# A cross-attention and FP4 feed-forward kernel: unused products in waits of its last steps, with new instruction orders on all five engines

## The chip, the cores and the metric

The kernel runs on 1 core of one Trainium2 chip. The metric is the device time of one execution in microseconds (us). The kernel before took 317.9 us, the median of 3 runs that lie between 317.29 and 318.16.

## What is computed

Eight batches of 256 rows and 256 columns, all float32. With `ln` for a layer norm without weights:

```
x = x + attention(ln(x), ctx, ctx) @ W_o        # 16 heads of 16 columns, softmax over 256 keys
z = ln(x)
h = silu(q(z) @ q(w_gate).T) * (q(z) @ q(w_up).T)   # 704 hidden columns
x = x + q(h) @ q(w_down).T
# q: blocks of 16 along the row; scale = max|block| / 6; every value is rounded
# to the grid 0, 0.5, 1, 1.5, 2, 3, 4, 6 times that scale
```

## The kernel before

**Work of one batch.** A batch is two tiles of 128 rows. The products of the feed-forward layer and the scores are made of float32r parts: an operand is split into a hi part (ScalarE copies it out of PSUM, `k_hi`, `z_hi`, `h_hi`) and a lo part (VectorE subtracts, `k_lo`, `z_lo`, `h_lo`), and TensorE multiplies the parts.

- Keys and queries are transposed (`k_transposes`, `q_transposes`, L1760), split, written to DRAM (`keep_k_hi` and others, L367) and read back as rows of `kT` and `qT` (`k_rows_hi`, L394; `q_rows_hi`, L400; `bias_rows`, L422), all from SyncE's queue.
- `scores` (L1779) makes one head at a time into one of two PSUM banks; VectorE's `maximum` (L1207) takes the row maxima. After eight heads the maxima go through a transpose (`max_transposes`, L1788), ScalarE and a transfer into `qT`, and `scores_less_max` (L1800) makes the scores again, transposed and less the maximum; ScalarE's `exp` (L778) follows.
- `values` (L1818) multiplies four heads at a time; `out_transposes` (L1831), VectorE's `invert` and `divide`, `att_transposes` (L1842) and `project` (L1855) end the attention, and `add_attention` (L1241) adds it to x.
- `statistics2`, `variance2`, `rstd2_of` and `normalize_z` make z. The quantizer is a round trip: VectorE finds block maxima, scales and inverses (`largest` L1257, `scale` L1262, `inverse` L1267, `negated` L1272); GpSimd multiplies (`by_scale` L574; `z_by`, `h_by` call it); ScalarE takes magnitudes (L799); VectorE rounds (`plus` L1278, `minus` L1283); GpSimd multiplies back (`times_scale` L580; `z_times`, `h_times`). Then TensorE transposes (`z_transposes`, `h_transposes` L1905).
- `gate_up` (L1891) makes three chunks for each of two tiles (256, 256 and 192 columns of gate and as many of up, six products each). ScalarE's `tanh` (L830) and `up_out` (L840), VectorE's `gated` (L1328) and GpSimd's `times_up` (L594) make h. `down` (L1920, eighteen products) and VectorE's `add_down` (L1340) end the batch; `store` (L428) writes a tile.

**Order.** Each engine's program is written out by hand as `first_steps`, one `step` that is run four times (steps 4 to 7), and `last_steps`. In a step `at[k]` is the batch in stage k, so up to six batches are under way. The engines meet only in semaphores; an instruction that waits holds back all behind it on its engine. PSUM has four rings of two banks (scores, scoresT, mix, ffn). The lists `SCORES_FIRST` to `FFN_LAST` (L44 to L78) give the order in which uses go through a ring, so each use waits until the one two before it in the list is done. The weights are quantized in `first_steps` as well.

In the last batch z is quantized in two halves (`z_last(0)`, `z_last(1)`, transposed by `z_last_transposes`, L1864), and h in two column parts for each tile (`h_last(t, 0)` with 512 columns, `h_last(t, 1)` with 192).

**Unused products** are already there at the start: `warm(k)` issues four products of 128 x 512 into an ffn bank that nothing reads.

```
def warm(k):
    wide = ident_r[:, :].unsqueeze(1).to_broadcast([P, 4, P])
    for i in range(4):
        nc.tensor.matmul(GR.banks[k % 2][:, :], ident_r[:, :], wide, start=True, stop=True)
```

**What TensorE runs after batch 7's scores, before the change** (batch, tile, chunk):

```
... h_T(5,0,0)  slm(7,15)  values(7,2)  h_T(5,0,1)  values(7,3)  z_T(6)  out_T(7,0)  down(5,0)  out_T(7,1)
gate(6,0,0)  att_T(7)  gate(6,0,1)  project(7)  gate(6,0,2)  h_T(5,1,0..1)  gate(6,1,0..2)  down(5,1)
h_T(6,0,0..1)  z_last_T(0)  down(6,0)  gate(7,0,0..2)  h_T(6,1,0..1)  z_last_T(1)  gate(7,1,0..2)
down(6,1)  h_T(7,0,0..1)  down(7,0)  h_T(7,1,0..1)  down(7,1)
```

## Time and profile before

| | |
|---|---|
| median of 3 runs | 317.9 us |
| profiled execution, whole | 317.47 us |
| its span, first to last instruction | 315.6 us |
| busy: TensorE, VectorE, ScalarE, GpSimd | 285.4, 268.3, 179.9, 157.4 us |
| mean granted TensorE clock | 0.989 |

The profile is of one execution. PE is TensorE, PEld its weight loads, DVE VectorE, ACT ScalarE, POOL GpSimd, SP SyncE; L1891 is a line of the kernel. A row of a timeline reads: start, duration, engine, line, operation, tile written and tiles read, count, and in brackets how long the engine idled before it and what ended that. Matmuls overlap: their durations are longer than the distance from one to the next.

### The profile page before, as it was taken

The page shows a single profiled execution, that of the slowest core. Times are in us where ns is not written, and L with a number is a line of the kernel's source. Part 1 is how long each engine was busy: PE and PEld are TensorE (multiplying, and loading weights), DVE is VectorE, ACT ScalarE, POOL GpSimd, SP SyncE. Part 2 cuts the span into 40 slices and gives each one's busy share as a digit, 9 for nine tenths or more (in the row PEclk, how much of TensorE's full clock was granted, in tenths as well). Part 3 has the DMA queues.
Part 4 walks back from the last instruction along what each step waited for, and adds up shares of the span by engine and source line. Part 5 has one row for each costly group of instructions (what it writes and reads, how often), then busy time and mean ns, then how long its engine had stood idle before and what let it go on. Part 6 is the DMA issues. An engine that isn't in the chain of part 4 may idle for free.

```text
span 315.6 us, 6227 instructions
## 1 busy us (share of the span) xinstructions
PE 285.4 (90%) x2100; PEld 232.9 (74%) x2100; DVE 268.3 (85%) x628; ACT 179.9 (57%) x385; POOL 157.4 (50%) x186
## 2 busy tenths in 40 slices
PE   6787899899999999999999999999999999669864
PEld 5566667677786898788879887796687769358664
DVE  7978899999689999999999999788796566976872
ACT  9830488568449464857585667555545673423521
POOL 8718422433245447644662656256414654674670
PEclk9999999999999999999999999999999999998979
DMA  7999712637406900790097017400000000000000
GB/s 237 344 249 265 214 45 78 163 106 201 100 4 188 219 20 0 228 199 18 2 281 158 3 46 214 99 19 2 2 20 2 3 33 17 3 17 17 1 19 33
DMA packets 31311, 30.51 MB, mean 97 GB/s; under 512 B 2336, under 2 KB 31016, under 8 KB 31280
## 3 DMA queue, kind: packets, MB, share of 16 engines
q1 hardware_dynamic: 30992, 29.85, 35.0%
q8 instruction: 17, 0.28, 0.4%
q10 hardware_dynamic: 288, 0.26, 0.3%
q14 instruction: 14, 0.11, 0.1%
HBM read 19.34 MB, written 10.50 MB: 95 GB/s over the span
## 4 chain that ended last, share of the span: by engine, by line
PE 60%; DVE 18%; ACT 6%; issue 4%; DMA 4%; POOL 3%; SPq 3%; ACTq 0%; DVEq 0%; POOLq 0%
PE ffn_bank L1891 15%; PE ffn_bank L1920 9%; PE scores_bank L1779 8%; PE mix_bank L1818 8%; PE scoresT_bank L1800 8%; DVE neg_max L1207 6%; PE mix_bank L1855 3%; PE ffn_bank L1905 2%; PE mix_bank L1760 2%; PE mix_bank L1831 2%; DVE h_small L1257 2%; DMA qT<-query_terms 1%; DVE hT_lo L1335 1%; DMA kT<-bias_rows 1%; SPq L400 1%
## 5 line engine op out<-in xcount | busy, mean ns | idle before, releaser
L778 ACT ACTIVATE probs<-scoresT_bank 128x512 f32<-128x512 f32 x128 | 74.3, 600 | 33.9 <-PE scoresT_bank L1800 32.4
L1207 DVE TENSOR_REDUCE neg_max<-scores_bank 128x2 f32<-128x512 f32 x128 | 85.2, 682 | 7.5 <-PE scores_bank L1779 6.9
L1779 PE MATMUL scores_bank<-kT,qT 98*128 98x256 f32 x256 | 54.0, 306 | 6.7 <-DVE neg_max L1207 3.2
L1800 PE MATMUL scoresT_bank<-qT,kT 100*128 100x256 f32 x256 | 53.0, 299 | 2.0 <-ACT probs L778 2.0
L1779 PEld LDWEIGHTS scores_bank<-kT,qT 98*128 98x128 f32 x256 | 38.8, 189 | 18.7 <-DVE neg_max L1207 8.4
L594 POOL TENSOR_TENSOR h<-h,h_abs 128x256 f32<-128x256 f32 (+1 forms) x48 | 38.1, 798 | 24.3 <-DVE h L1328 24.0
L1800 PEld LDWEIGHTS scoresT_bank<-qT,kT 100*128 100x128 f32 x256 | 39.0, 190 | 8.4 <-ACT probs L778 4.4
L1891 PE MATMUL ffn_bank<-wgu_hi,zT_hi 128*128 128x512 f32 (+1 forms) x96 | 38.0, 395 | 4.1 <-DVE h L1328 1.6
L580 POOL TENSOR_TENSOR h<-h,h_small 128x704 f32<-128x704 f32 (+2 forms) x18 | 22.7, 1262 | 33.3 <-DVE h L1283 33.3
L574 POOL TENSOR_TENSOR h<-h,h_small 128x704 f32<-128x704 f32 (+2 forms) x18 | 22.6, 1256 | 31.5 <-DVE h_small L1267 20.2
L1891 PE MATMUL ffn_bank<-wgu_lo,zT_hi 128*128 128x512 f32 (+1 forms) x96 | 36.0, 376 | 0.0
L1891 PE MATMUL ffn_bank<-wgu_hi,zT_lo 128*128 128x512 f32 (+1 forms) x96 | 36.0, 375 | 0.0
L1818 PE MATMUL mix_bank<-probs,v_aug 128*32 128x256 f32 x512 | 34.1, 385 | 0.5 <-issue 0.4
L1920 PE MATMUL ffn_bank<-wdT_hi,hT_hi 128*128 128x256 f32 x96 | 29.1, 303 | 2.5 <-DVE hT_lo L1335 2.2
L830 ACT ACTIVATE h<-ffn_bank 128x256 f32<-128x256 f32 (+1 forms) x48 | 17.4, 362 | 23.9 <-PE ffn_bank L1891 23.4
L1920 PE MATMUL ffn_bank<-wdT_lo,hT_hi 128*128 128x256 f32 x96 | 28.4, 296 | 0.0
L1920 PE MATMUL ffn_bank<-wdT_hi,hT_lo 128*128 128x256 f32 x96 | 28.3, 295 | 0.0
L851 ACT ACTIVATE hT_hi<-ffn_bank 128x512 fp32r<-128x512 f32 (+1 forms) x32 | 15.6, 490 | 22.3 <-PE ffn_bank L1905 21.7
L1328 DVE SCALAR_TENSOR_TENSOR h<-h,ffn_bank 128x256 f32<-128x256 f32 (+1 forms) x48 | 18.8, 391 | 10.4 <-ACT h_abs L840 10.2
L1891 PEld LDWEIGHTS ffn_bank<-wgu_hi,zT_hi 128*128 128x128 f32 x96 | 18.1, 188 | 8.8 <-DVE h L1328 2.4
L1767 PE MATMUL ffn_bank<-ident_r 128*128 128x512 f32 x80 | 22.2, 428 | 2.5 <-ACT ident_r L722 2.5
L1920 PEld LDWEIGHTS ffn_bank<-wdT_hi,hT_hi 128*128 128x128 f32 x96 | 19.6, 204 | 3.6 <-DVE hT_lo L1335 2.6
(108 smaller groups left out, 599.1 us busy)
## 6 DMA issues: line engine op xcount, KB each, us to landing
kT<-key_terms SPq DMA_DIRECT2D x24, 256.0 KB
qT<-query_terms SPq DMA_DIRECT2D x48, 128.0 KB, 4.0
x_all<-in_x SPq DMA_DIRECT2D x8, 256.0 KB, 4.2
ctx_in<-in_ctx SPq DMA_DIRECT2D x8, 256.0 KB, 3.5
key_terms<-k_hi SPq DMA_DIRECT2D x8, 256.0 KB, 2.8
query_terms<-q_hi SPq DMA_DIRECT2D x8, 256.0 KB, 2.2
query_terms<-q_lo SPq DMA_DIRECT2D x8, 256.0 KB, 3.5
key_terms<-k_lo SPq DMA_DIRECT2D x8, 256.0 KB, 2.9
```

Source lines behind the costliest of these rows:

```text
L574: nc.gpsimd.tensor_tensor(by_block(q.x), by_block(q.x), spread(q.small[:, NORM, 0:q.n], q.n), ALU.mult).then_inc(q.normalized, 1)
L580: nc.gpsimd.tensor_tensor(by_block(q.x), by_block(q.x), spread(q.small[:, NEGSCALE, 0:q.n], q.n), ALU.mult).then_inc(q.quantized, 1)
L594: nc.gpsimd.tensor_tensor(h[:, t, n:n + width], h[:, t, n:n + width], h_abs[:, t, n:n + width], ALU.mult).then_inc(s_h[t], 1)
L778: nc.scalar.activation(probs[:, hd % PROBS, :, :].rearrange("p t i -> p (t i)"), bank[:, :], ACT.Exp).then_inc(free, 1)
L1207: nc.vector.tensor_reduce(neg_max[:, :, hd], bank[:, :].rearrange("p (t j) -> p t j", j=S), AX.X, ALU.max, negate=True).then_inc(free, 1)
L1328: nc.vector.scalar_tensor_tensor(part, part, 1.0, bank[:, 0:width], ALU.add, ALU.mult).then_inc(free, 1)
L1767: nc.tensor.matmul(GR.banks[k % 2][:, :], ident_r[:, :], wide, start=True, stop=True)
L1779: mm = nc.tensor.matmul(bank[:, t * S:(t + 1) * S], qT[b.odd][0:K_MAX, hd, t * P:(t + 1) * P], kT[b.odd][0:K_MAX, hd // 2, :], start=True, ...
L1800: mm = nc.tensor.matmul(bank[:, t * S:(t + 1) * S], kT[b.odd][0:K_EXP, hd // 2, t * P:(t + 1) * P], qT[b.odd][0:K_EXP, hd, :], start=True, ...
L1818: mm = nc.tensor.matmul(bank[32 * j:32 * j + 32, 0:S], v_aug[b.odd][:, kt, hd, :], probs[:, hd % PROBS, kt, :], start=(kt == 0), stop=(kt ...
L1891: mm = nc.tensor.matmul(bank[:, 0:2 * width], zT[i][:, kc, t * P:(t + 1) * P], wgu[j][:, kc, 2 * n:2 * n + 2 * width], start=(k == 0), sto ...
L1920: mm = nc.tensor.matmul(bank[:, 0:D], hT[i][:, c, :], wdT[j][:, c, :], start=(k == 0), stop=(k == len(terms) - 1))
```

## The change

1. TensorE gets `fill(n)`, n products of 128 x 512 into a bank of the scoresT ring that nothing reads any more:

```diff
+            def fill(n):
+                wide = ident_r[:, :].unsqueeze(1).to_broadcast([P, 4, P])
+                for _ in range(n):
+                    nc.tensor.matmul(TR.banks[0][:, :], ident_r[:, :], wide, start=True, stop=True)
```

2. It stands at thirteen places of TensorE's `last_steps`, 46 products in all, and the order around them is new:

```diff
+                values(of[7], 2)
+                for hd in range(14, 16):
+                    scores_less_max(of[7], hd)
                 down(of[4], 1)
...
+                values(of[7], 3)
                 h_transposes(of[5], 0, 0)
...
+                out_transposes(of[7], 0)
                 h_transposes(of[5], 0, 1)
...
+                out_transposes(of[7], 1)
+                fill(2)
                 z_transposes(of[6])
...
                 down(of[5], 0)
...
+                att_transposes(of[7])
                 gate_up(of[6], 0, 0)
...
+                for i in range(0, 2):
+                    project(of[7], i)
                 gate_up(of[6], 0, 1)
...
+                h_transposes(of[5], 1, 0)
+                fill(2)
                 gate_up(of[6], 0, 2)
...
+                h_transposes(of[5], 1, 1)
+                fill(6)
+                for i in range(0, 2):
                     gate_up(of[6], 1, i)
+                fill(2)
                 down(of[5], 1)
+                gate_up(of[6], 1, 2)
+                fill(2)
                 for i in range(0, 2):
                     h_transposes(of[6], 0, i)
+                fill(10)
                 z_last_transposes(0)
                 down(of[6], 0)
...
+                for i in range(0, 2):
                     gate_up(of[7], 0, i)
...
                 z_last_transposes(1)
...
+                gate_up(of[7], 0, 2)
+                h_transposes(of[6], 1, 0)
+                fill(4)
+                h_transposes(of[6], 1, 1)
+                fill(2)
+                for i in range(0, 2):
                     gate_up(of[7], 1, i)
+                fill(4)
+                gate_up(of[7], 1, 2)
                 down(of[6], 1)
...
+                h_transposes(of[7], 0, 0)
+                fill(4)
+                h_transposes(of[7], 0, 1)
+                fill(4)
                 down(of[7], 0)
+                fill(2)
                 for i in range(0, 2):
                     h_transposes(of[7], 1, i)
+                fill(2)
                 down(of[7], 1)
```

3. `first_steps`, `step` and `last_steps` of all five engines are reordered, and the ring lists with them. The operations are the same. What the prediction speaks of:

- SyncE, start: `mask_load`, `x_load(1)` and `load_ctx(0)` go ahead of the gate weights. `keep_k_lo(0)`, `bias_keep` and `keep_q_lo(0)` all go ahead of the row loads of batch 0 (before, `k_rows_hi` to `q_rows_lo` were issued with other transfers in between).
- ScalarE, start: `ones_k(1)` goes behind `q_hi(1)`. VectorE, start: `statistics1(1)` and `k_lo(0)` go ahead of the first weight reduction `w_largest(0)`, which goes, with `mask_bias`, ahead of `q_lo(0)`.
- The step is cut at another place: `scores_less_max` of heads 0 to 4, `scores` of heads 13 to 15, `values(3)`, `z_transposes`, `out_transposes`, `h_transposes(0, 1)`, `down(0)` and `gate_up(0, 0)` now stand in the step before, and so do GpSimd's `z_by` and `times_up(1, 0)`. `load_ctx` goes from the head of SyncE's step to behind the row loads and `store(0)`.
- In ScalarE's step `tanh(1, 1)` comes after `exp(15)`. In VectorE's step `negated`, `plus(h)`, `plus(z)`, `minus(h)` and `minus(z)` stand between `maximum(9)` and `maximum(10)`.
- GpSimd, end of the program:

```diff
+                by_scale(z_last(0))
+                by_scale(z_last(1))
                 h_by(of[6], 0)
                 times_up(of[6], 1, 0)
                 h_times(of[6], 0)
-                times_up(of[6], 1, 1)
-                by_scale(z_last(0))
-                by_scale(z_last(1))
-                times_up(of[6], 1, 2)
+                for i in range(1, 3):
+                    times_up(of[6], 1, i)
                 times_scale(z_last(0))
                 h_by(of[6], 1)
+                times_scale(z_last(1))
                 h_times(of[6], 1)
```

- VectorE, end of the program: `add_down(of[6], 0)` goes from behind `plus` and `minus` of batch 6's second tile to ahead of them, and of batch 7's first tile the wide part `h_last(0, 0)` is quantized ahead of the narrow `h_last(0, 1)`.

## Rows read from the trace of the kernel before

**Rows 1.** The page, its span and the granted clock in 40 slices.

```profile
span 315.6 us, 6227 instructions
...
PEclk9999999999999999999999999999999999998979
```

**Rows 2.** Busy time by stretches (stretch, length, engines' busy us, clock, DMA).

```profile
24.40:40.00 15.60, 13.50 (x76) 10.67 (x77) 13.56 (x26) 4.53 (x7) 9.57 (x8) 1.00 0.82 234
...
100.00:200.00 100.00, 98.98 (x815) 83.75 (x814) 95.22 (x229) 64.32 (x149) 53.14 (x64) 1.00 0.49 122
...
268.00:308.00 40.00, 30.01 (x157) 23.99 (x156) 31.54 (x79) 14.47 (x38) 25.67 (x31) 0.91 0.03 11
```

**Rows 3.** VectorE's timeline at the start.

```profile
6.46 1.75 DVE L1257 TENSOR_REDUCE w_small<-w_raw 128x96 f32<-128x1536 f32 x1 [0.28 <-DMA w_raw<-in_L_ffn_w_gate]
...
11.74 0.68 DVE L1196 TENSOR_TENSOR q_lo<-mix_bank,q_hi 128x512 fp32r<-128x512 f32 x1
```

**Rows 4.** The chain that ended last, at the start (start, us, what).

```profile
15.45 0.60 SPq L400
...
19.19 0.55 SPq L400
...
19.79 4.48 DMA qT<-query_terms
```

**Rows 5.** The chain that ended last, at the end.

```profile
245.40 1.38 PE ffn_bank L1891 x6
...
250.97 2.15 PE ffn_bank L1920 x18
...
255.75 0.44 PE ffn_bank L1905 x4
...
304.72 3.67 PE ffn_bank L1920 x18
...
310.62 2.39 PE ffn_bank L1920 x18
```

**Rows 6.** TensorE's timeline at the start, unused products.

```profile
2.48 6.13 PE L1767 MATMUL ffn_bank<-ident_r 128*128 128x512 f32 x16 [2.48 <-ACT ident_r L722]
...
16.13 6.62 PE L1767 MATMUL ffn_bank<-ident_r 128*128 128x512 f32 x28
```

**Rows 7.** TensorE's timeline at the end.

```profile
254.04 0.99 PE L1800 MATMUL scoresT_bank<-qT,kT 100*128 100x256 f32 x4 [0.45 <-ACT probs L778]
255.25 0.50 PE L1800 MATMUL scoresT_bank<-qT,kT 100*128 100x256 f32 x2 [0.21 <-ACT probs L778]
...
257.73 1.07 PE L1818 MATMUL mix_bank<-probs,v_aug 128*32 128x256 f32 x16
...
265.69 1.89 PE L1855 MATMUL mix_bank<-wo,attT 128*128 128x256 f32 x8
...
283.30 0.44 PE L1864 MATMUL mix_bank<-ident,z 128*128 128x128 f32 x2 [2.55 <-POOL z L580]
...
291.27 0.34 PE L1891 MATMUL ffn_bank<-wgu_hi,zT_lo 128*128 128x384 f32 x1
...
294.58 0.50 PE L1891 MATMUL ffn_bank<-wgu_hi,zT_hi 128*128 128x512 f32 x1 [0.93 <-DVE zT_lo L1319]
```

**Rows 8.** GpSimd's timeline at the end.

```profile
265.32 1.31 POOL L594 TENSOR_TENSOR h<-h,h_abs 128x256 f32<-128x256 f32 x1 [2.66 <-DVE h L1328]
...
268.81 0.73 POOL L594 TENSOR_TENSOR h<-h,h_abs 128x256 f32<-128x256 f32 x1
...
277.43 1.40 POOL L580 TENSOR_TENSOR h<-h,h_small 128x704 f32<-128x704 f32 x1
```

**Rows 9.** VectorE's timeline at the end.

```profile
288.42 0.41 DVE L1340 TENSOR_TENSOR x_all<-x_all,ffn_bank 128x256 f32<-128x256 f32 x1
...
296.72 0.36 DVE L1283 SCALAR_TENSOR_TENSOR h<-h_abs,h 128x192 f32<-128x192 f32 x1
...
305.59 1.10 DVE L1283 SCALAR_TENSOR_TENSOR h<-h_abs,h 128x192 f32<-128x192 f32 x1
```

More of the change, by code:

```diff
@@ L1515, in step @@
+                run(q_lo, at[0])
+                run(of_z(scale), at[3])
+                run(maximum, at[1], 7)
+                run(add_down, at[5], 1)
+                run(gated, at[4], 1, 0)
+                run(maxima_hi, at[1], 0)
                 run(of_z(inverse), at[3])
                 run(of_z(negated), at[3])
-                run(of_h(negated), at[4], 0)
+                run(maxima_lo, at[1], 0)
+                for hd in range(8, 10):
+                    run(maximum, at[1], hd)
                 if s == 4:
@@ L1519, in step @@
                     w_lo(2, 2)
[L1520 to L1522 removed]
+                run(of_h(negated), at[4], 0)
                 run(of_h(plus), at[4], 0)
@@ new lines, in last_steps @@
+                z_lo(of[5])
+                of_h(inverse)(of[4], 1)
+                invert(of[6], 0)
+                divide(of[6], 0)
+                maximum(of[7], 12)
+                of_h(negated)(of[4], 1)
+                invert(of[6], 1)
+                add_down(of[4], 0)
+                divide(of[6], 1)
+                of_h(plus)(of[4], 1)
+                maximum(of[7], 13)
+                of_h(minus)(of[4], 1)
+                for i in range(0, 2):
+                    gated(of[5], 0, i)
@@ new lines, in step @@
+                run(scores, at[1], 13)
+                run(h_transposes, at[4], 0, 1)
+                for hd in range(1, 3):
+                    run(scores_less_max, at[1], hd)
+                run(z_transposes, at[3])
+                run(scores, at[1], 14)
+                run(scores, at[1], 15)
+                run(out_transposes, at[2], 0)
+                run(down, at[4], 0)
+                run(scores_less_max, at[1], 3)
+                run(out_transposes, at[2], 1)
+                run(scores_less_max, at[1], 4)
```

1282 lines of the change are left out of this document (614 added, 668 removed).

## The prediction

> **What bounds the kernel now.** I read the page's first two parts, then the busy time by stretches, then the chain that ended last, then the timelines of its head and its tail. The profiled execution took 317.47 us, 1.87 more than its span of 315.6 [rows 1], and 0.43 under the median of 317.9. The sum below is made against 317.47, and 0.43 is added at the end.
>
> Three stages have three limits [rows 2]. In the head (to 40 us) the first scores wait for a chain of transfers, and after that VectorE sets the pace with the maxima. From 100 to 200 us TensorE is busy 98.98 of 100 us and VectorE 95.22: TensorE bounds, VectorE has 4.78 us per 100 in hand. From 268 us on nothing is full: TensorE 30.01 of 40, VectorE 31.54, GpSimd 25.67. There one batch after the other goes from gate and up products over ScalarE, VectorE, GpSimd and back, and the length of that round is the time. The granted clock is full except in the tail, where it is 0.91 over those 40 us [rows 1, 2].
>
> **The change, part by part. Head.** New orders on all queues. SyncE no longer puts the gate weights ahead of the second x and the first context, ScalarE makes one block of ones later, so the keys' hi part comes earlier; but VectorE's first weight reduction (1.75 us) now goes ahead of q_lo of batch 0, which ends at 12.42 now [rows 3]. So q_lo ends at 14.2 at the latest. SyncE has put its wait for it ahead of all row loads: ten issues of up to 0.60 us stand behind it and end at about 20.2. Now the loads that land last are two issues from 19.19 on, to 20.4, and the first of them takes 4.48 us to land [rows 4]. The first scores start at 24.4 either way. I take 0; at best the 2.04 us that VectorE idles in 24.4 to 40 [rows 2] go, at worst SyncE ends 1 us later.
>
> **Steady steps.** The loop is cut at another place: five exponent heads, the first gate product, z's transposes and the last values now stand in the step before. The products are the same, so TensorE's sum is. On SyncE load_ctx moves behind six row loads and a store, some 9 us later; its reader, k_transposes, stands 18 us of products behind, so that is covered; without cover it would be a stall of one landing, some 4.5 us [rows 4]. On GpSimd z_by and one times_up move a step ahead: it is busy 53.14 of 100 [rows 2], free of cost as long as VectorE's minus is in time. I take 0 for the stage; below it can gain TensorE's 1.02 us per 100, above it loses what VectorE waits beyond 4.78.
>
> **Tail, by checkpoints of TensorE.** Prices: a gate product of six matmuls about 1.40 us (for the narrow third, 384 of 512 columns, three quarters of it, 1.05), a down product 2.15, four transposes 0.44 and two 0.22 [rows 5]; a fill product 0.236 at full clock, by 28 of them in 6.62 us [rows 6]. The change adds 46 fills, 10.9 us, all after batch 7's out_transposes. TensorE's idle time in 268 to 308 alone is 9.99 [rows 2], so they fit about as a whole; each block costs only what it overhangs.
>
> (a) The projection of batch 7 starts at 265.69 [rows 7]. Six h transposes of batch 5 (0.66) move from ahead of the last values to behind, so those start at 257.07 instead of 257.73. Behind them then stand, 1.00 for themselves, 0.44 + 0.44 + 0.22 + 0.44 of transposes, two fills 0.47, z 0.44, down 2.15, att 0.44, one gate 1.40 (now two): 264.5. Gain 1.2 us. In the old order TensorE also waits for exponents here, 0.45 and 0.21 [rows 7], where now gate products stand; I leave that for the range.
>
> (b) z of batch 7, first half, is transposed at 283.30 [rows 7], as its scaling on GpSimd stood behind the whole of batch 6's first half. Now it is scaled right after it is normalized, and its last step follows h_times(6,0), which ends at 278.83 as before [rows 8] since the same three GpSimd operations stand ahead. TensorE then goes, after 0.1 for the hand-over: six h transposes 0.66, fill(10) 2.36, z. That is 281.95: gain 1.35. The fill costs here: z itself is ready about 1 us earlier, so ten are some four too many.
>
> (c) The third gate product of batch 7's first half ends at 291.61 [rows 7]. The second of the three now waits for VectorE to run add_down of batch 6, which stands behind a plus and a minus and comes at 288.42 [rows 9], some 4 us after z; the new order has add_down ahead of both. So the products run on: 281.95 + 0.22 + 2.15 + 1.40 + 1.40 + 0.22 + 1.05 = 288.4. Gain 3.2.
>
> (d) From there to the next gate product took 2.97 us (to 294.58) [rows 7]; kept. Then two gates 2.80, fill(4) 0.94, narrow gate 1.05, down 2.15, transposes 0.44, fill(4) 0.94, 0.22, fill(4) 0.94: the down product of batch 7's first half at 300.85 instead of 304.72 [rows 5]. If the round over the other engines keeps its length of 13.11 instead, 301.5. I take the products, because the wait they replace was on VectorE's order (the narrow part was done ahead of the wide one, now behind). Gain 3.9.
>
> (e) That down product takes 3.67 us, the last one 2.39 [rows 5]: TensorE had idled before it, the slice of the page shows a clock of 7 tenths [rows 1], and so part of these products ran at 1.2 instead of 2.4 GHz. The fills are meant to stand in that idle time; I take 2.15. Then fill(2) 0.47, which overhangs, and the old 2.23 to the last product (310.62): 305.7. Gain 4.9, which the end keeps, as the store behind it is the same.
>
> Against that stands what the walk does not hold. A minus over 192 columns took 1.10 us in one place and 0.36 in another [rows 9], a times_up 1.31 and 0.73 [rows 8]: the long ones lie beside an operation of the other engine, GpSimd or VectorE. The new order packs both closer; I allow one of each, 0.74 + 0.58 = 1.3 us. So 4.9 - 1.3 = 3.6, and 317.47 - 3.6 + 0.43 = **314.3 us**.
>
> The Trainium skill, SBUF — State Buffer, section "Who interferes with whom", says of these pairs that a VectorE instruction with two SBUF inputs and a GpSimd instruction that reads SBUF exclude each other for the whole instruction, so the later one waits it out. By that rule the longer rows are the normal case wherever both engines have work, and the sum would be that of the third rival rather than the allowance above; the trace bears it out for some pairs and not for others.
>
> **The rivals.** *VectorE becomes the bound of the steady steps.* In the new step its second-half gated product waits for a tanh that ScalarE runs behind the last exponent, and plus, plus, minus, minus of h and z stand in one row between two maxima. Up to 4.78 us of waiting per 100 cost nothing; beyond that each is time, over 1.8 such stretches (80 to 260). With 8 us instead, 3.2 x 1.8 = 5.8 us: 320.1. For it speaks how full VectorE is, against it that the two score banks let TensorE run two heads ahead. Slower.
>
> *The tail grows no shorter, because fills are in the way at the low clock.* The first 16 warm-up products took 6.13 us, 0.383 each [rows 6]. At that price 26 fills that I have on the path cost 3.8 us more: 318.1. It decides from one clock fall ahead of fill(10) on; TensorE is denser there than before, which speaks against it.
>
> *VectorE and GpSimd block each other through the tail.* Between the projection and the last minus I count some ten places where a plus or minus meets a GpSimd operation of the other half. Half of the longer excess, 0.37, plus half of the other, 0.29, say 0.33 at ten: 3.3 us, of which 1.3 is in the sum; with as much again where it also holds up the next maximum, 1.0, the rest is 3.0: 317.3. No difference that can be measured.
>
> *The fills do nothing for the clock.* Then (e) loses its 1.5: 315.8, still faster, by the orders alone.
>
> *All goes well.* No blocking (1.3), the two waits for exponents gone (0.66), VectorE's idle time in the head gone (2.04): 314.3 - 4.0 = 310.3.
>
> **How the numbers follow.** A measurement of this kernel can tell about 0.3% from no change, 0.95 us. Forecast 0.40, all well 0.14, fills without effect on the clock 0.10: faster 0.64. Blocking 0.08 and fills in the way 0.06: same 0.14. VectorE as the bound 0.22: slower. The predicted time is the forecast's. The range goes from 309.5, a little under the best case, as far as 319.5, inside the slower rival, and leaves out more than half of that rival's chance and little else; the two ends of (d) and the head's 1 us lie within it. The three faster cases by themselves span 309.5 to 316.9.
>
> **What would show it.** Right: the last projection starts about 1 us earlier in its distance from the last values; z's first transposes come at once behind the ten fills; no wait for add_down between the first two gate products of batch 7; both last down products near 2.2 us, with the clock at 1.0 throughout; a tail from the last values to the end shorter by 3 to 5 us. Wrong: TensorE under 97 of 100 us in the middle, with waits for maxima or for gated products of VectorE; first scores later than 25.5 us; a fill block that ends after its successor's semaphore by more than 1.5 us; or a half-clock stretch that has only moved.

## The result and the profile after

The changed kernel took 304.38 us (median of 4 runs, 303.45 to 305.59), the kernel before in the same series 317.60 (median of 4, 316.95 to 318.16): 0.9595 of it, 95% interval 0.9568 to 0.9621. In another series (r16 below) it was 305.44 against 318.31, 0.9603 (0.9566 to 0.9639). So 13 us came off where 3.6 were forecast, and 304.4 lies under the forecast's low end of 309.5. The ratios, and the times of r1 below, leave out runs that were disturbed, with a longer time and mostly a lower clock than the others; of r1 these are two of four (310.55 and 311.05 us at a mean clock of 0.966 and 0.972, the other two at 0.98), so that r1 rests on two runs.

The page of the kernel after, where [rows 1] answers to the first and the last line:

```profile
span 303.7 us, 6319 instructions
...
PE 289.1 (95%) x2146; PEld 240.4 (79%) x2146; DVE 269.4 (89%) x628; ACT 180.7 (59%) x385; POOL 158.3 (52%) x186
...
DVE  6898799999989999899989998989989787778882
...
PEclk9998799999999999999999999999999999999999
```

The tail's clock is full; a dip in the start is new. The same instructions kept VectorE busy 269.4 us and GpSimd 158.3, where it was 268.3 and 157.4 before.

Its busy time by stretches, with the columns of [rows 2] (the third stretch ends earlier, as the program does):

```profile
24.40:40.00 15.60, 12.31 (x55) 10.02 (x56) 12.40 (x27) 2.94 (x4) 8.14 (x7) 0.78 0.65 199
100.00:200.00 100.00, 99.61 (x833) 85.58 (x833) 95.47 (x234) 64.47 (x150) 54.58 (x64) 1.00 0.45 119
268.00:296.00 28.00, 26.71 (x157) 22.51 (x157) 23.38 (x53) 10.20 (x27) 17.06 (x20) 1.00 0.06 20
```

From 100 to 200 us nothing much is gained: 0.63 us of TensorE, and VectorE stays where it was. The gain is in a stretch that [rows 2] leave out, the first part of the last steps, which ends with the last values of batch 7. The same view of the kernel before, for its repeated steps and for that part:

```profile
100.00:195.00 95.00, 94.53 (x778) 80.43 (x776) 90.72 (x221) 60.89 (x142) 51.54 (x63) 1.00 0.45 118
195.00:258.00 63.00, 59.19 (x460) 47.58 (x463) 48.59 (x114) 36.97 (x87) 30.73 (x35) 1.00 0.13 31
```

and of the kernel after, for the last part alone:

```profile
188.00:248.00 60.00, 59.91 (x500) 51.00 (x502) 52.85 (x121) 40.97 (x96) 33.27 (x37) 1.00 0.19 47
```

Before, VectorE is busy 48.59 of 63 us there, 77%, after 95% in the steps ahead, and TensorE 94%: neither bounds. TensorE's share hides more than it shows. A matmul's record is longer than its distance to the next (0.39 us at a distance of 0.23 for a gate product of 512 columns), so a short wait disappears in it; the count shows it, 460 matmuls in 63 us against 500 in 60.

The chain that ended last, the row of instructions of which each released the next, says who sets the pace there. Some pieces of it in the kernel before (start, us, what):

```profile
208.71 0.93 PE mix_bank L1855 x4
...
209.66 0.42 DVE x_all L1241
...
210.42 0.80 DVE h_small L1257
...
213.52 0.69 POOL rstd L551
...
214.54 1.40 POOL h L574
...
216.65 0.59 ACT probs L778
...
217.28 0.50 PE scoresT_bank L1800 x2
```

It leaves TensorE behind the projection of batch 5 and comes back 7.6 us later, by way of VectorE, GpSimd and ScalarE; five more detours, over VectorE or ScalarE, follow to 258 us. In the kernel after the chain of the same part goes from product to product on TensorE alone:

```profile
204.18 1.78 PE mix_bank L1859 x8
205.96 0.24 PE scores_bank L1783 x2
206.19 0.24 PE scoresT_bank L1804 x2
206.43 0.23 PE scores_bank L1783 x2
206.67 1.06 PE ffn_bank L1895 x6
207.73 0.24 PE scoresT_bank L1804 x2
```

TensorE's checkpoints after, in its timeline, answering to [rows 7] and to the last two of [rows 5]:

```profile
247.70 1.07 PE L1822 MATMUL mix_bank<-probs,v_aug 128*32 128x256 f32 x16
...
273.82 0.38 PE L1868 MATMUL mix_bank<-ident,z 128*128 128x128 f32 x2
...
280.37 0.34 PE L1895 MATMUL ffn_bank<-wgu_hi,zT_lo 128*128 128x384 f32 x1
```

and in the chain:

```profile
293.66 2.38 PE ffn_bank L1924 x18
...
298.77 2.40 PE ffn_bank L1924 x18
```

The last values come 10.03 us earlier (257.73), the last down product 11.85 (310.62). So 10.0 of the gain are made before the tail begins, and 1.8 in it. 0.66 of the 10.0 is work that was only moved, six transposes that now stand behind the last values.

**A measure for the experiments.** Each product is counted at the distance at which its like follow each other when nothing waits (0.2325 us for 512 columns, 0.119 for 256, 0.0625 for a product of values; unused ones at nothing): 240.1 us in every kernel here. The time that goes by beyond it is lost. The table has it, from each kernel's TensorE timeline, until 72 us of this work are done (the start), from 144 to 216 (M) and from 216 on (the tail), and the time from the start of the last values to that of the last down. The last values come at about 203 us of the work, so M holds the last steps ahead of them and some 13 us of work behind. Up to the last values alone, from 144, about 9.2 us are lost in before, r2, r5 and r7, about 1.4 to 2.8 where all steps up to them are in the new order or all but the first, and about 3.5 in r4 and r6. From 72 to 144 it is 2.0 to 2.2 in all of them except r12, with 3.1.

```
                                     start   M     tail   values to down   time, median
before                               42.8   11.7   16.3   52.89   317.6
after                                41.2    4.9   12.7   51.07   304.4
r16 after, once more                 40.8    6.3   12.7   51.08   305.4
r1  after, no unused products        40.3    5.3   14.3   52.43   306.2
r2  before, then after's tail        44.0   13.4   12.7   51.07   316.5
r3  after, then before's tail        41.8    5.6   16.4   54.84   309.0
r4  before, then after's last steps  44.8    7.0   12.6   51.05   310.3
r5  after's start, then before       44.4   11.9   14.6   51.56   318.3
r6  before with after's middle       45.5    7.0   16.3   54.79   312.8
r7  before + unused products         42.6   12.5   16.1   53.65   318.3
r8  before, one move                 44.8   11.2   17.2   53.80   317.7
r9  before's start, then after       41.6    5.4   12.6   51.08   307.3
r10 after + products in the start    38.6    5.6   12.7   51.05   303.8
r13 before, four moves               42.3   12.1   15.0   52.03   316.8
r14 before, six moves                43.2   14.9   15.7   53.08   320.1
r15 before, five moves               43.7   14.7   15.0   52.48   320.0
```

### The profile page after: what moved, and what is told of

It is laid out like the page before. It is cut to its first block, busy times and chain, and to the rows that moved or that the text cites. A ratio compares the mean times of both kernels' runs of the same rounds, so it can differ in the third digit from the quotient of the medians.

```text
span 303.7 us, 6319 instructions
## 1 busy us (share of the span) xinstructions
PE 289.1 (95%) x2146; PEld 240.4 (79%) x2146; DVE 269.4 (89%) x628; ACT 180.7 (59%) x385; POOL 158.3 (52%) x186
## 4 chain that ended last, share of the span: by engine, by line
PE 69%; DVE 17%; issue 4%; ACT 4%; DMA 3%; SPq 2%; POOL 0%; DVEq 0%; ACTq 0%
PE ffn_bank L1895 18%; PE ffn_bank L1924 11%; PE scores_bank L1783 8%; PE mix_bank L1822 8%; PE scoresT_bank L1804 8%; DVE neg_max L1200 6%; PE mix_bank L1859 4%; PE ffn_bank L1909 3%; PE scoresT_bank L1765 2%; PE mix_bank L1758 2%; DMA kT<-key_terms 2%; PE mix_bank L1835 2%; DVE w_raw L1276 2%; DMA query_terms<-q_hi 1%; ACT qT L728 1%
## 5 line engine op out<-in xcount | busy, mean ns | idle before, releaser
L1783 PE MATMUL scores_bank<-kT,qT 98*128 98x256 f32 x256 | 56.9, 311 | 4.1 <-DVE neg_max L1200 2.0
L1783 PEld LDWEIGHTS scores_bank<-kT,qT 98*128 98x128 f32 x256 | 40.8, 196 | 13.6 <-DVE neg_max L1200 5.9
L1804 PE MATMUL scoresT_bank<-qT,kT 100*128 100x256 f32 x256 | 50.8, 297 | 0.6 <-ACT probs L773 0.4
L592 POOL TENSOR_TENSOR h<-h,h_abs 128x256 f32<-128x256 f32 (+1 forms) x48 | 36.5, 769 | 22.6 <-DVE h L1321 22.5
L1895 PE MATMUL ffn_bank<-wgu_hi,zT_hi 128*128 128x512 f32 (+1 forms) x96 | 37.1, 386 | 0.4 <-DVE h L1321 0.4
L578 POOL TENSOR_TENSOR h<-h,h_small 128x704 f32<-128x704 f32 (+2 forms) x18 | 24.6, 1366 | 23.7 <-DVE h L1276 23.7
L572 POOL TENSOR_TENSOR h<-h,h_small 128x704 f32<-128x704 f32 (+2 forms) x18 | 22.6, 1259 | 25.2 <-DVE h_small L1260 22.2
L1924 PE MATMUL ffn_bank<-wdT_hi,hT_hi 128*128 128x256 f32 x96 | 27.9, 290 | 1.5 <-DVE hT_lo L1328 0.7
L1924 PE MATMUL ffn_bank<-wdT_lo,hT_hi 128*128 128x256 f32 x96 | 27.1, 282 | 0.0
L1924 PE MATMUL ffn_bank<-wdT_hi,hT_lo 128*128 128x256 f32 x96 | 27.1, 282 | 0.0
L1822 PEld LDWEIGHTS mix_bank<-probs,v_aug 128*32 128x32 f32 x512 | 14.1, 109 | 11.8 <-issue 3.9
L549 POOL TENSOR_TENSOR rstd<-var,neg_half 128x2 f32<-128x2 f32 x16 | 11.1, 694 | 19.3 <-DVE neg_mean L1158 19.2
```

Source lines behind the costliest of these rows:

```text
L572: nc.gpsimd.tensor_tensor(by_block(q.x), by_block(q.x), spread(q.small[:, NORM, 0:q.n], q.n), ALU.mult).then_inc(q.normalized, 1)
L578: nc.gpsimd.tensor_tensor(by_block(q.x), by_block(q.x), spread(q.small[:, NEGSCALE, 0:q.n], q.n), ALU.mult).then_inc(q.quantized, 1)
L592: nc.gpsimd.tensor_tensor(h[:, t, n:n + width], h[:, t, n:n + width], h_abs[:, t, n:n + width], ALU.mult).then_inc(s_h[t], 1)
L1783: mm = nc.tensor.matmul(bank[:, t * S:(t + 1) * S], qT[b.odd][0:K_MAX, hd, t * P:(t + 1) * P], kT[b.odd][0:K_MAX, hd // 2, :], start=True, ...
L1804: mm = nc.tensor.matmul(bank[:, t * S:(t + 1) * S], kT[b.odd][0:K_EXP, hd // 2, t * P:(t + 1) * P], qT[b.odd][0:K_EXP, hd, :], start=True, ...
L1822: mm = nc.tensor.matmul(bank[32 * j:32 * j + 32, 0:S], v_aug[b.odd][:, kt, hd, :], probs[:, hd % PROBS, kt, :], start=(kt == 0), stop=(kt ...
```

## The experiments

**Which part of the change carries the gain.** In r2 to r6 and r9 each engine's program is one list of calls. Up to a meeting point it follows one kernel, and all calls that are then left follow the other's order. Of each list the diff shows TensorE's where they meet, and the other four are cut at the same work.

r1, the change without its 46 unused products:

```diff
                 out_transposes(of[7], 1)
-                fill(2)
                 z_transposes(of[6])
...
-                fill(10)
                 z_last_transposes(0)
```

> The changed kernel with its 46 unused products left out, all orders as they are. Theory 1 (the new orders of the last steps ahead of the last values give most of the 13.2 us): only the lower clock of the tail comes back, 1 to 3 us, 305.4 to 307.4 us. Theory 2 (the unused products and the clock give most): 310 us or more. Theory 3 (the way the loop is cut, what state the repeated step hands to the last steps, gives most): as theory 1, 305.4 to 307.4.

306.2 us (305.73 and 306.69). By these two runs the products are worth 0.8 to 1.8 us, 1.36 in the way from last values to last down. Theory 2 falls, and r2 says the same from the other side: nearly all of the gain is there without them.

r2, the kernel before with the tail of the changed one:

```diff
                 values(of[7], 3)
-                z_transposes(of[6])
                 out_transposes(of[7], 0)
-                down(of[5], 0)
                 out_transposes(of[7], 1)
-                gate_up(of[6], 0, 0)
+                fill(2)
+                z_transposes(of[6])
+                down(of[5], 0)
                 att_transposes(of[7])
```

> The kernel before on all engines until the last values of batch 7 (TensorE), their last exp (ScalarE) and what stands beside these on the other engines; from there the order of the changed kernel with its 46 unused products. Theory 1: only the tail's share, 2 to 3.5 us off, 314.1 to 315.6 us. Theory 2: most of the gain, 308 us or less. Theory 3: as theory 1.

316.53 us, 0.9979 of before (0.9940 to 1.0017). That is 1.2 us off, less than Theory 1 had, and not told apart from nothing. The new tail is there in full (51.07, 1.8 less than before). The last values come 1.13 us later than in before (258.86), and the start, where the two programs are the same, accounts for it (44.0 against 42.8). The tail is no place of 10 us.

r3, the mirror:

```diff
                 values(of[7], 3)
                 h_transposes(of[5], 0, 0)
-                out_transposes(of[7], 0)
                 h_transposes(of[5], 0, 1)
-                out_transposes(of[7], 1)
-                fill(2)
                 z_transposes(of[6])
+                out_transposes(of[7], 0)
                 down(of[5], 0)
```

> The mirror of it: the changed kernel on all engines until the last values of batch 7, from there the order of the kernel before, without unused products. Theory 1: 8 to 10 us of the gain stay, 306.5 to 309 us. Theory 2: 314 us or more. Theory 3: as theory 1.

308.97 us, 0.9735 (0.9663 to 0.9807): 8.8 us of the gain stand without the new tail, as Theories 1 and 3 have it, and not Theory 2. The four runs are two pairs, 307.06 and 307.34 us at a mean clock of 0.98, 310.61 and 310.72 at 0.967. The profile is of the second kind: the first down products of batches 6 and 7 take 3.54 and 3.66 us from their start to the next product, where 2.2 is usual. So in the old tail, without unused products, the clock falls more in some runs than in others, and what the products are worth is not one number.

r4, the kernel before through its repeated steps, then the last steps of the changed one:

```diff
                 h_transposes(of[3], 0, 0)
-                scores_less_max(of[6], 0)
-                h_transposes(of[3], 0, 1)
                 values(of[5], 3)
+                scores_less_max(of[6], 0)
                 scores(of[6], 13)
+                h_transposes(of[3], 0, 1)
                 scores_less_max(of[6], 1)
```

> The kernel before on all engines through its first steps and its four repeated steps, and after them the order of the changed kernel for all that is left, with its unused products. Theory 1: about 7.7 us of the part ahead of the last values and 2 to 3.5 of the tail come off, 305.5 to 309 us. Theory 2: the same. Theory 3 (the loop's new cut gives it): only the tail, 314 to 316 us.

310.30 us, 0.9774 (0.9724 to 0.9824), 1.3 over the expected 309. The new order of the last steps gives 7.4 us behind the old loop, so Theory 3 falls as well. 5 to 6 us to the changed kernel are left; 3.6 to 4.0 of them are in the start by these profiles (44.8 against 41.2 and 40.8), though the same start took 42.8 in before.

r6, only the middle: the last steps up to the last values in the new order, the tail that of before. At its beginning the diff is that of r4, at its end:

```diff
                 values(of[7], 3)
+                h_transposes(of[5], 0, 0)
+                h_transposes(of[5], 0, 1)
                 z_transposes(of[6])
                 out_transposes(of[7], 0)
```

> The kernel before, with only the part of its last steps between the end of the repeated steps and the last values of batch 7 in the order of the changed kernel (TensorE, VectorE, ScalarE, GpSimd); the start, the repeated steps and the tail are of the kernel before, no unused products. Theory 1: about 6.8 us come off in this stretch and up to 2 are lost again where the orders meet, 311 to 313.5 us. Rival (the tail's orders and products carry the gain, the middle's only together with them): 316 us or more.

312.78 us, 0.9847 (0.9784 to 0.9911), in the range of Theory 1. With start and tail as before, 5.1 us come off, and M falls from 11.7 to 7.0. The way from the last values on is 1.9 us longer than in before (54.79 against 52.89).

r5 and r9, the start:

```diff
                 gate_up(of[1], 0, 0)
                 gate_up(of[1], 0, 1)
+                max_transposes(of[3], 1)
                 att_transposes(of[2])
                 scores_less_max(of[3], 5)
                 scores(of[4], 0)
-                gate_up(of[1], 0, 2)
```

> The changed kernel's order on all engines through its first steps and its first repeated step (the one with the last weights' transposes), and after them the order of the kernel before for all that is left; no unused products. Theory 1 (three pieces: start and first repeated step, last steps ahead of the last values, tail): the start's share alone, 2 to 3.5 us off, 314.2 to 315.7 us, up to 1 more where the two orders meet; product time lost until three tenths of the work are done near 41 us, against 43 to 45 in the profiles that begin as the kernel before. Rival (the profiles' difference in the start is scatter between executions): 317 to 318 us.

318.26 us, 0.9998 (0.9955 to 1.0041), a miss for Theory 1. Until 48 us of the products the profile has lost 39.7, as little as the changed kernel (40.4), and between 56 and 72 it loses 4.4, where the two orders meet; before loses 1.1 there. This run settles nothing about the start. r9 lets the orders meet one step earlier, behind the first steps, and the other way round:

```diff
                 scores(of[2], 12)
+                values(of[1], 3)
                 scores_less_max(of[2], 0)
                 scores_less_max(of[2], 1)
-                values(of[1], 3)
                 z_transposes(of[0])
-                scores_less_max(of[2], 2)
                 scores(of[2], 13)
```

> The kernel before on all engines through its first steps alone, and after them the order of the changed kernel for all that is left, its unused products included. The profiles that begin as the kernel before lose 5.9 to 6.3 us of product time while work 24 to 56 is done, those that begin as the changed one 2.9 to 3.6. Theory 1 (the start is a piece of its own, worth 2 to 3 us): 306.4 to 308 us. Rival (the start's lead is made up or given back in the repeated steps; all of the gain is in the last steps): 304 to 305 us. A third way (what is lost where two orders meet is as large as the pieces): 309 us or more.

307.29 us, 0.9686 (0.9631 to 0.9742): 1.9 to 2.9 us over the changed kernel, as Theory 1 has it. The times carry this more than the profiles. Ten that begin as the kernel before lose 43.8 us on the mean by 72 us of work, the five that begin as the changed one 41.1 (r5 and r10 left out, r11 and r12 below taken in), a difference of 2.8. But r9's own profile, not among the ten, loses 41.6, and profiles of one and the same start lie up to 3.9 apart (41.6 to 45.5).

The pieces measured alone, 5.1 (r6), 1.2 (r2) and 1.9 to 2.9 (r9), make 8.2 to 9.2 of the 13 us. The rest goes to no single piece: it is lost where orders meet, or stands only when the pieces are together; no run here separates these.

**Unused products elsewhere.** r7 puts 46 of them into the tail of before, with nothing moved:

```diff
                 gate_up(of[7], 0, 2)
+                fill(4)
                 h_transposes(of[6], 1, 0)
+                fill(2)
                 h_transposes(of[6], 1, 1)
...
                 h_transposes(of[6], 0, 1)
+                fill(10)
                 z_last_transposes(0)
```

> The kernel before with 46 unused products put into the waits of its tail, nothing else moved. Theory 1 (they act on the clock alone): 1 to 2 us off, 315.7 to 316.7 us, granted clock 0.99 or more, the first down product of the last batch near 2.4 us in place of 3.67. Theory 2 (they are the change's main gain): 312 us or less. Rival (put into the way): 318 us or more.

318.30 us, 1.0021 (0.9992 to 1.0051): the rival's time, though the clock did what Theory 1 said. It rose to 0.995, and the first down product of batch 7 came to 2.4 us; the time stayed. TensorE's timeline shows one block in the way:

```profile
292.24 0.34 PE L2328 MATMUL ffn_bank<-wgu_hi,zT_lo 128*128 128x384 f32 x1
292.41 1.09 PE L2198 MATMUL scoresT_bank<-ident_r 128*128 128x512 f32 x4
293.34 0.60 PE L2342 MATMUL ffn_bank<-ident,h 128*128 128x128 f32 x4
...
295.94 0.50 PE L2328 MATMUL ffn_bank<-wgu_hi,zT_hi 128*128 128x512 f32 x1 [1.10 <-DVE zT_lo L1563]
```

The four unused products hold back h's transposes: 1.10 us from the start of the gate's last matmul to theirs, 0.64 before with the wait for VectorE in it. z's transposes stand behind, and then the gate product waits 1.10 us for VectorE (0.93 before [rows 7]). What the clock gives, the round over the other engines takes.

r10 puts eleven more into the start of the changed kernel, where warm-up products and scores run at half clock:

```diff
                 warm(17)
+                fill(4)
                 scores(of[0], 0)
                 scores(of[0], 1)
+                fill(2)
                 scores(of[0], 2)
```

> The changed kernel with 11 more unused products in the waits of its first scores (four ahead of the first, two ahead of the third, two ahead of the ninth, one ahead of the eleventh, the first transposes of the maxima and the twelfth), where its granted clock falls to 0.5 at 28 to 32 and 36 to 38 us. If TensorE at half speed bounds that stretch: clock 0.95 or more there, 1 to 2.5 us off, 302 to 303.4 us. Rival (VectorE's maxima and weight rows bound it): the clock rises and the time stays, 304.4 us. The other side (products put in the way): 305 us or more.

303.79 us, 0.9567 (0.9522 to 0.9612). That is 0.59 and 1.65 us under the two medians of the changed kernel, and the intervals of the ratios overlap: between the two forecasts, the fastest version here, but not told apart from the changed one. Two stretches of the changed kernel's start, then the same of r10:

```profile
26.00:30.00 4.00, 3.33 (x13) 2.76 (x14) 3.00 (x5) 0.00 (x0) 4.00 (x4) 0.76 0.58 178
...
34.00:38.00 4.00, 3.42 (x17) 3.05 (x18) 3.32 (x10) 0.37 (x1) 1.79 (x3) 0.61 0.48 143
```

```profile
26.00:30.00 4.00, 3.60 (x21) 2.73 (x20) 3.52 (x8) 0.00 (x0) 3.17 (x3) 1.00 0.70 220
...
34.00:38.00 4.00, 3.83 (x27) 3.07 (x27) 4.00 (x12) 2.10 (x4) 1.79 (x3) 1.00 0.57 187
```

The clock is full and TensorE gets more done. VectorE is then busy 4.00 of 4 us in the second stretch: next to bound.

**How the waits of the middle come about.** r8 moves one instruction of before:

```diff
                 up_out(of[4], 1, 0)
-                h_mag(of[4], 0)
                 exp(of[6], 9)
                 h_hi(of[3], 1, 1)
                 exp(of[6], 10)
+                h_mag(of[4], 0)
                 exp(of[6], 11)
```

> The kernel before with one instruction moved: on ScalarE the magnitudes of h of batch 4's first half (0.79 us, which waits 0.68 us for GpSimd at 215.96) go behind three later exps. Theory 1, local form (a ScalarE instruction that waits for another engine holds back exps that TensorE waits for): the wait of 0.47 us and the one of 0.40 ahead of the scores at 217.28 go, and by the end 0.3 to 1 us is left of it, 316.7 to 317.4 us. Rival (behind the wait the next one is as late, the stretch is bound by VectorE's chain): the waits appear one or two instructions later and nothing is left, 317.7 us.

317.71 us, 0.9992 (0.9955 to 1.0029): the rival's time; what the move does is too small for the times. The profile shows it. ScalarE, then TensorE, in the kernel before:

```profile
215.96 0.79 ACT L799 ACTIVATE h_abs<-h 128x704 f32<-128x704 f32 x1 [0.68 <-POOL h L574]
216.65 0.58 ACT L778 ACTIVATE probs<-scoresT_bank 128x512 f32<-128x512 f32 x1
```

```profile
215.81 1.07 PE L1818 MATMUL mix_bank<-probs,v_aug 128*32 128x256 f32 x16
217.28 0.50 PE L1800 MATMUL scoresT_bank<-qT,kT 100*128 100x256 f32 x2 [0.40 <-ACT probs L778]
```

and in r8, TensorE:

```profile
217.79 1.07 PE L2255 MATMUL mix_bank<-probs,v_aug 128*32 128x256 f32 x16
218.79 0.50 PE L2237 MATMUL scoresT_bank<-qT,kT 100*128 100x256 f32 x2
```

The step from the values to the next product of scores is 1.00 us in place of 1.47. An instruction that waits for GpSimd had held the exps behind it, and TensorE with them. The Trainium skill, TensorE: Matmul & The Clock Gate, section "Architectural detail: the array is 16× 32×32, not 1× 128×128", says that ScalarE and VectorE take their instructions strictly in order; these rows of ScalarE agree.

r13 undoes four such places on ScalarE:

```diff
                 z_mag(of[5])
+                exp(of[6], 12)
                 maxima_out(of[7], 0)
                 tanh(of[4], 1, 1)
-                exp(of[6], 12)
...
+                exp(of[7], 3)
                 tanh(of[5], 0, 0)
...
-                exp(of[7], 3)
...
+                exp(of[7], 7)
                 h_mag(of[5], 0)
...
-                exp(of[7], 7)
```

> The kernel before with four instructions moved on ScalarE in its last steps, nothing else: the magnitudes of h (batch 4, first half) behind three exps as before; the exp of head 12 of batch 6 ahead of the copy of batch 7's maxima, for which ScalarE waits 1.22 us at 221.35; the exp of head 3 of batch 7 ahead of two tanhs, the first of which it waits for at 238.47 (1.18 us); the exp of head 7 of batch 7 ahead of the magnitudes of h at 246.22. By the matmuls' spacing the waits behind these are 0.47, 1.1, 0.7 and 0.45 us. If queue order on ScalarE makes them and nothing stands close behind: 1.5 to 2.7 us off, 315 to 316.4 us, values to values (first of head quad 1 of batch 6 to the last of batch 7) 39.3 to 40.4 us in place of 41.9. Rival (the next wait takes their place): less than 0.5 us, 317.5 us or more.

316.81 us against 317.27 for the kernel before, 0.9993 (0.9962 to 1.0024): the rival by the ratio. By 200 us of the work it had lost 6.2 us since 144 where before lost 7.6; by 208 all of that was back, and the last values come 41.92 us after those of quad 1 of batch 6 (215.34 to 257.26), to the hundredth as before (215.81 to 257.73). ScalarE, there:

```profile
251.04 0.63 ACT L912 ACTIVATE z_abs<-z 128x512 f32<-128x512 f32 x1 [0.74 <-POOL z L648]
251.58 0.36 ACT L900 ACTIVATE oT<-mix_bank 128x256 f32<-128x256 f32 x1
251.84 1.08 ACT L891 ACTIVATE probs<-scoresT_bank 128x512 f32<-128x512 f32 x2
```

The magnitudes of z wait for GpSimd, with six exps behind them. r15 takes them out of the way too:

```diff
                 exp(of[7], 9)
-                z_mag(of[6])
                 out_of_values(of[7], 1)
...
                 exp(of[7], 13)
+                z_mag(of[6])
                 exp(of[7], 14)
```

> The kernel before with the four moves on ScalarE and a fifth: the magnitudes of z of batch 6, which in the profile with four moves wait 0.74 us for GpSimd at 251.04 with six exps behind them, go behind four of those exps. With four moves the product time lost by work 200 was 1.3 us less than in the kernel before and came back by work 208. If single instructions in front of exps make the waits one by one: the gain now stays to the last values, which come 40 to 41 us after the values of quad 1 of batch 6 in place of 41.9, and 1 to 2 us are off, 315.3 to 316.3 us. Rival (a chain over several engines bounds the stretch): again nothing by the last values, or later, as z's own steps now come later: 317 us or more.

320.01 us, 1.0048 (1.0022 to 1.0075), half a per cent slower: the rival. VectorE, then TensorE, in r15:

```profile
255.74 0.69 DVE L1522 SCALAR_TENSOR_TENSOR z<-z_abs,z 128x512 f32<-128x512 f32 x1 [4.33 <-ACT z_abs L912]
256.35 0.35 DVE L1572 SCALAR_TENSOR_TENSOR h<-h,ffn_bank 128x192 f32<-128x192 f32 x1
```

```profile
256.84 1.08 PE L2342 MATMUL ffn_bank<-ident,h 128*128 128x128 f32 x4 [1.58 <-DVE h L1572]
```

On VectorE z's next step stands ahead of a gated product of h. It now waits 4.33 us for ScalarE, and TensorE, whose order has h's transposes next, waits 1.58. r14 adds two other moves to the four:

```diff
+                add_down(of[3], 1)
                 h_largest(of[4], 1)
...
-                add_down(of[3], 1)
...
                 scores_less_max(of[7], 9)
-                down(of[4], 1)
                 scores_less_max(of[7], 10)
...
                 scores_less_max(of[7], 12)
+                down(of[4], 1)
```

> The same with two more moves: on VectorE the addition of batch 3's second down ahead of the largest of h (batch 4, second half; TensorE waits 0.39 us for it at 230.54), and on TensorE batch 4's second down behind two more products of scores, between which it waits for exps (0.60 and 0.73 us at 252.96 and 254.04). If queue order makes these waits: another 0.8 to 1.5 us off, 313.7 to 315.4 us, values to values 38 to 39.5 us. Rival: no faster than the one with four moves.

320.12 us, 1.0088 (1.0056 to 1.0120), slower by 0.9%: the rival again. TensorE's waits from 195 to 262 us (total, times, longest):

```profile
PE scoresT_bank L2237 <- ACT probs L891: 2.7, 4, 1.7
PE ffn_bank L2328 <- DVE zT_lo L1548: 0.5, 1, 0.5
PE ffn_bank L2357 <- DVE h L1572: 0.3, 1, 0.3
```

The 0.39 us for the addition is gone from them, but with the down behind the two products of scores the second of these now waits 1.66 us for its exp. The clock is 0.50 from 254 to 256 us, just behind that wait, and the down takes 3.40 us (254.22 to 257.62) where 2.15 is usual.

**Delays on purpose.** r11 and r12 put an idle copy ahead of every third exp, in the kernel before and in the changed one:

```diff
+                if (b.n * HEADS + hd) % 3 == 0:
+                    nc.scalar.activation(late[:, :, :], ident[:, :].unsqueeze(1).to_broadcast([P, 2, P]), ACT.Copy)
                 nc.scalar.activation(probs[:, hd % PROBS, :, :].rearrange("p t i -> p (t i)"), bank[:, :],
```

> The kernel before with an idle copy (128 x 256, about 0.37 us by the oT copies of that shape) on ScalarE ahead of every third exp, 43 in all: scattered delays of one kind. If the orders of before stand without slack: more than 3 us slower, 321 us or more, and more than the changed kernel loses by the same copies. Rival (both orders are as tolerant): the same loss in both within 1 us.

> The changed kernel with the same 43 idle copies on ScalarE. If its orders leave slack between what makes an operand and what takes it: at most 1.5 us slower, 304.4 to 306 us. Rival (as tolerant as the kernel before): the same loss as there within 1 us. Third (its orders are tighter, as TensorE waits less in them): it loses more than the kernel before.

320.70 against 318.05 us for the kernel before (1.0105, 1.0051 to 1.0158), and 307.71 for the changed one, 2.3 to 3.3 over its medians. The 43 copies took 417 and 421 ns each, 18 us in all. Both lose nearly the same, the rival, and both forecasts of the first theory (321 us or more, 306 or less) were missed: for delays of this kind the new orders are no more tolerant. From 72 to 144 us of the work it is the loop of before that loses nothing (2.0), while the changed one goes from 2.2 to 3.1.

r16, the changed kernel once more:

> The changed kernel with nothing altered, on the same chip as its neighbour of this call, for the size of the whole effect there: 303.5 to 305.6 us, as measured. If its time depends on the chip by more than the pieces compared (products left out 306, products in the start 303.8): outside that.

305.44 us, 0.9603 (0.9566 to 0.9639): within what was expected, 1.1 over the first series.

## Why the prediction was wrong

**The step that failed is "Steady steps. ... I take 0 for the stage".** It was read from one stretch, 100 to 200 us, and carried on to 260 ("over 1.8 such stretches (80 to 260)"); the stretches of [rows 2] jump from 200 to 268. What was left out is no steady stage, so the term of 0 was put on it without a row. VectorE falls to 77% there, and the chain that ended last, which the prediction quotes from this very part for its prices [rows 5], goes through VectorE, GpSimd and ScalarE. r6 shows what the orders of that part alone are worth in its time: 5.1 us, with what is lost at two meeting points in it; by M, some of which lies behind the last values, it is 6.4 (12.0 on the mean of before, r5 and r7 to 5.6 of after, r16, r1, r3, r9, r10 and r12). For the steps between, the 0 held (2.0 to 2.2 lost in both).

**Head: 0 predicted, 1.9 to 2.9 us measured** (r9's time; 1.6 between the profiles of before and after). The first scores did come later, at 25.28 in place of 24.41, inside the "at worst 1 us". But the head's term ended at 40 us, and what the new start gains comes behind that: while products 24 to 72 are made, before loses 7.0 us and after 4.1, against 35.8 and 37.1 ahead of them.

**Tail: direction right, size not, and the gain misplaced.** From the start of the last values to that of the last product the walk had 48.63 us (257.07 to 305.7) where before has 52.89, a gain of 4.3, of which 1.3 was taken off again. It took 51.07: a gain of 1.8. The walk was short by 2.44 us: 1.24 of them in (b), 0.44 in (c), 0.50 in (d) and 0.26 in (e).

(a) The projection starts 8.01 us after the last values, before 7.96: no gain where 7.43 was walked.

(b) z's transposes do come right behind the ten unused products, but 26.12 us after the last values, where the walk had 24.88 and before 25.57. The step that failed is "its last step follows h_times(6,0), which ends at 278.83 as before". That would be 21.76 us after the last values; it was 23.04, as GpSimd now waits for VectorE ahead of it, where [rows 8] show no wait:

```profile
269.35 1.39 POOL L578 TENSOR_TENSOR h<-h,h_small 128x704 f32<-128x704 f32 x1 [2.12 <-DVE h L1276]
```

The unused products ahead are not the cause: r1, without any, has it end after 22.91. The ten behind it overhang by 0.9 us (z is ready at 272.93, they end at 273.82), as much as the walk gave them.

(c) From z's transposes to the end of the third gate product it took 6.89 us in place of 8.31, where the walk had 6.45: most of the gain came, but not for the reason given. The wait for add_down cost 0.26 us in before: the second gate product starts at 288.89, 0.49 behind the last part of the first, where 0.23 is usual. What was slow was the down product of batch 6 ahead of them, 3.73 us in before and 2.22 after. Its first part and what follows it, and the clock between, in before:

```profile
283.50 0.36 PE L1920 MATMUL ffn_bank<-wdT_hi,hT_hi 128*128 128x256 f32 x1
...
287.23 0.40 PE L1891 MATMUL ffn_bank<-wgu_hi,zT_hi 128*128 128x512 f32 x1
```

```profile
285.00:287.00 2.00, 2.00 (x11) 2.00 (x11) 1.52 (x3) 0.79 (x1) 0.83 (x1) 0.50 0.00 0
```

The clock is at the lower of its two levels there (0.50, 1.2 in place of 2.4 GHz). This is the 8 in the clock's line of [rows 1], which the prediction passed over; it spoke of the 7 alone. As the walk priced this product at 2.15, it had the clock's gain in it by luck.

(d) From there to the first down product of batch 7 it took 12.95 us, before 13.11, in the walk 12.45: the round over the other engines nearly kept its length, the other end that (d) names.

(e) That down product takes 2.38 us by the chain in place of 3.67, and the way from it to the last one 5.11 in place of 5.90 (4.85 in the walk).

So two down products that no longer run at the low clock give 1.5 and 1.3 us, more than the whole 1.8 of the tail: there the clock is the gain, and the new orders with their unused products give a part of it back.

**The rivals.** VectorE as the bound of the steady steps did not come: TensorE 99.61 of 100, VectorE 95.47. VectorE and GpSimd in each other's way did not either: their busy time rose by 1.1 and 0.9 us over the whole span. The Trainium skill, SBUF — State Buffer, section "Who interferes with whom", would let a VectorE instruction with two SBUF inputs and a GpSimd instruction that reads SBUF shut each other out; scaling z on GpSimd took 1.06 us in one place of before (218.41) and 1.66 in r13 (249.35, beside such an instruction of VectorE), so pairs do meet, but the change made hardly more of them. Unused products in the way is what r7 shows, though not at the low clock: its tail, at a clock of 0.99, takes 53.65 us, while r13 and r5, with the same orders and without the products, take 52.03 and 51.56. "All goes well" counted two waits for exponents, 0.66; they were two of eleven waits that TensorE's rows of before show from 195 to 258 us.

What stays open: which of the orders in the middle matters most. Taken apart by single moves they give nothing (r13 to r15); r6 exchanged four engines' orders at once.

## What to carry to other kernels

Read the busy time by stretches without a gap: where no engine is full, ask the chain that ended last who sets the pace, for there the orders alone can be worth several us (5.1 here). Waits that came from the order of queues were not undone here by moving one to six instructions, as the next queue had the old order and handed the wait on; the orders of four engines made together did it. Unused products keep the clock up and so make a stretch repeat, but what a block overhangs is paid: the ten ahead of z cost 0.9 us here, and with all 46 the next down product took 1.5 us less than without any (r1), while in the old order of r7 nothing was left.

## What the runs showed of the hardware that was not expected

With the new tail and its unused products the way from the last values to the last down took 51.05 to 51.08 us in seven profiles on several chips (after, r2, r4, r9, r10, r12, r16); with the orders of before and no such products 51.56 to 54.84 in eight of the table and r11's 52.85. So that tail repeats to 0.03 us. Part of what scatters without them is where the clock falls. From its start to the next product, the first down product of batch 6 and that of batch 7 took 3.73 and 3.51 us in before, 3.74 and 3.98 in r8 (53.80), 3.31 for that of batch 7 alone in r14 (53.08), 2.23 and 2.22 in r13 (52.03) and r5 (51.56). It is not all of it: r3 and r6, with 54.8, have no slower ones than r8. In r1 the product of batch 6 is the slow one, by the chain:

```profile
273.94 3.89 PE ffn_bank L1924 x18
```

And one instruction less ahead of an exp can be seen to the hundredth of a microsecond in a trace (1.47 to 1.00) while ten timings of the kernel cannot tell it from nothing.
